# Adding the paired sums of two more chunks per tile by accumulating DMAs, and chunk 0's transfers issued earlier

## What was changed

Chunks 3 and 5 of each tile are treated like the even ones: ScalarE aligns the first sums, DMAs add them onto the second, and TensorE scores 4 sums of the chunk in place of 8. Their transfers are one of three steps and one of the last step alone, and they are issued behind the gathers of chunk v = n + 6. The last step's alignment is put between the second and the third relu wave of the next chunk's first step. `g_cross` covers all chunks, and the two semaphores are one per parity. The transfers of chunk 0 are issued behind the gathers of chunk 4 instead of those of chunk 6.

```diff
+def one_stream(n):
+    return n % 2 == 0 or n % CHUNKS in (3, 5)
+
+def streams_until(n):
+    return sum(one_stream(each) for each in range(n % 2, n, 2))
...
             def add_pairs(n):
-                for j in range(0, R, 2):
-                    steps = slice(high_slot(0, j), high_slot(0, j) + 2)
-                    pool.wait_ge(aligned, R * (n // 2) + j + 2)
-                    pool.wait_ge(sum_ready, SLOTS + PAIRED * (R * n + j + 2))
-                    pool.dma_start(high[:, steps, 1], high[:, steps, 0], accum_op=ALU.add).then_inc(added, 16)
+                for begin, end in ((0, R // 2), (R // 2, R)) if n % 2 == 0 else ((0, R - 1), (R - 1, R)):
+                    steps = slice(high_slot(n % 2, begin), high_slot(n % 2, begin) + end - begin)
+                    pool.wait_ge(aligned[n % 2], R * streams_until(n) + end)
+                    pool.wait_ge(sum_ready, SLOTS + PAIRED * (R * n + end))
+                    pool.dma_start(high[:, steps, 1], high[:, steps, 0], accum_op=ALU.add).then_inc(added[n % 2], 16)
...
                 gather_chunk(v)
-                if v >= ADDED_BEHIND and v % 2 == 0:
+                if v == TURNS_HELD:
+                    add_pairs(0)
+                elif v > ADDED_BEHIND and one_stream(v - ADDED_BEHIND):
                     add_pairs(v - ADDED_BEHIND)
-            for n in range(ALL_CHUNKS - ADDED_BEHIND, ALL_CHUNKS, 2):
-                add_pairs(n)
+            for n in range(ALL_CHUNKS - ADDED_BEHIND, ALL_CHUNKS):
+                if one_stream(n):
+                    add_pairs(n)
...
                 for w in range(WAVES):
+                    if w == HALVES and j == 0 and n % 2 == 0 and n > 0 and one_stream(n - 1):
+                        align(n - 1, R - 1)
...
-                    if n % 2 == 0 and j > 0:
+                    if j > 0 and one_stream(n):
                         align(n, j - 1)
-                    elif n % 2 == 1 and j == 0:
+                    elif j == 0 and n % 2 == 1:
                         align(n - 1, R - 1)
...
-                opening = 1 if n % 2 == 0 else 0
+                opening = 1 if one_stream(n) else 0
                 if opening == 1:
-                    pe.wait_ge(added, 16 * R // 2 * (n // 2 + 1))
+                    pe.wait_ge(added[n % 2], 32 * (streams_until(n) + 1))
```

More of the change, by code:

```diff
@@ L195, in build @@
         g_shift = sb("g_shift", [P, B // 2])
-        g_cross = sb("g_cross", [P, R * ALL_CHUNKS // 2])
+        g_cross = sb("g_cross", [P, R * ALL_CHUNKS])
         ids_sb = sb("ids_sb", [P, IDS + TILES + 2], I32)
@@ L274, in build @@
         sum_ready = sem("sum_ready")
-        aligned = sem("aligned")
-        added = sem("added")
+        aligned = [sem(f"aligned{i}") for i in range(2)]
+        added = [sem(f"added{i}") for i in range(2)]
         sign_ready = sem("sign_ready")
@@ L448, in _, with align @@
             act.sem_inc(hidden_ready, RING)
+            def align(n, j):
+                first = high[:, high_slot(n % 2, j), 0]
+                act.wait_ge(sum_ready, SLOTS + PAIRED * (R * n + j) + 1)
+                act.activation(first, first, ACT.Copy, scale=g_cross[:, R * n + j:R * n + j + 1]
+                               ).then_inc(aligned[n % 2], 1)
             def relu(s, n, k, j):
                 for w in range(WAVES):
+                    if w == HALVES and j == 0 and n % 2 == 0 and n > 0 and one_stream(n - 1):
+                        align(n - 1, R - 1)
                     pair, half, at_ring = w // HALVES, w % HALVES, 2 * wave_slot(n, j, w)
@@ L464, in relu @@
                         scale=g_size[:, at] if half else 1.0).then_inc(hidden_ready, 1)
[L466 to L471, removed]
             def copy_mix(u, slot):
@@ L605, in _ @@
                 dve.tensor_scalar(shift[:, pair], size[:, pair], bias[:, w:w + 1], None, ALU.mult).then_inc(g_step, 1)
-            of_even = g_sign[:].rearrange("p (n s j) -> p j n s", n=ALL_CHUNKS, j=PAIRED)[:, :, 0:ALL_CHUNKS:2]
-            dve.tensor_tensor(g_cross[:].rearrange("p (n s) -> p n s", s=R), of_even[:, 0], of_even[:, 1], ALU.mult
-                              ).then_inc(g_step, 1)
+            of_pair = g_sign[:].rearrange("p (s j) -> p j s", j=PAIRED)
+            dve.tensor_tensor(g_cross[:], of_pair[:, 0], of_pair[:, 1], ALU.mult).then_inc(g_step, 1)
             def multiply(s, m, tile_parity, parity):
```

## What the kernel has to compute

```python
e = jnp.stack([tbl_0[ids[:, 0]], ..., tbl_32[ids[:, 32]]], axis=1)          # 2048 x 33 x 128
row, col = np.triu_indices(33, k=1)
inner = e[:, row] * e[:, col]                                                # 2048 x 528 x 128
fm = jax.nn.relu(jnp.einsum('bpd,ad->bpa', inner, attn_W) + attn_b)
scores = jnp.einsum('ba,bpa->bp', gnn_feature, fm)
attn = jax.nn.softmax(scores, axis=1)
attn_output = jnp.einsum('bp,bpd->bd', attn, inner) * 100.0
h = jnp.concatenate([gnn_feature, attn_output, gnn_feature], axis=1)
h = jnp.maximum(h @ W_top1 + b_top1, 0.0)
h = jnp.maximum(h @ W_top2 + b_top2, 0.0)
y = h @ W_top3
```

## The kernel as it stood

| | before |
|---|---|
| median of 3 runs | 2226.26 us |
| the profiled execution's own time | 2227.06 us |
| its span in the trace | 2225.3 us |
| TensorE (PE) busy | 2192.2 us, 99% |
| VectorE (DVE) busy | 2094.1 us, 94% |
| ScalarE (ACT) busy | 1838.1 us, 83% |
| GpSimd (POOL) busy | 1208.2 us, 54% |
| chain that ended last | PE 92%, ACT 2%, issue 2%, POOL 2%, DMA 1% |
| queue 0 (gathers and accumulating transfers) | 103.85 MB, its packets 24.3% of the 16 DMA engines' span |

### One profiled run, no edit

The page is one execution under the profiler, slowest core; times in us unless marked ns, Lnnn a source line. Parts: engine busy times, 40 slices in busy tenths (PEclk is TensorE's granted clock), DMA queues, the critical chain, the costliest instruction groups (busy, mean ns, idle before and its releaser), DMA issues.

```text
span 2225.3 us, 93025 instructions
## 1 busy us (share of the span) xinstructions
PE 2192.2 (99%) x41204; PEld 1299.5 (58%) x41204; DVE 2094.1 (94%) x1923; ACT 1838.1 (83%) x2637; POOL 1208.2 (54%) x664
## 2 busy tenths in 40 slices
PE   8699999999999999999999999999999999999998
PEld 5355556555565555556555555655556555555654
DVE  7589999999999999999999999999999999999984
ACT  7488888888888888888888888888888888888882
POOL 8655655556465555655655465664655555575100
PEclk9899999999999999999999999999999999999999
DMA  5334334353443443344353443434344343433333
GB/s 176 80 72 97 80 86 102 81 111 77 98 96 73 99 95 92 80 95 101 72 114 87 89 93 82 102 85 103 81 92 96 82 100 85 100 81 84 81 71 94
DMA packets 160540, 203.81 MB, mean 92 GB/s; under 512 B 81780, under 2 KB 82436, under 8 KB 159492
## 3 DMA queue, kind: packets, MB, share of 16 engines
q0 software_dynamic: 51712, 103.85, 24.3%
q1 hardware_dynamic: 108420, 93.96, 14.6%
HBM read 83.44 MB, written 45.10 MB: 58 GB/s over the span
## 4 chain that ended last, share of the span: by engine, by line
PE 92%; ACT 2%; issue 2%; POOL 2%; DMA 1%; DVE 0%; SPq 0%; POOLq 0%; DVEq 0%
PE raw L796 78%; PE scores L812 8%; PE raw L765 3%; PE raw L747 2%; POOL x_turn L400 2%; PE raw L890 1%; ACT low L461 1%; ACT skewed L488 1%; PE raw L886 1%; ACT high L461 1%; DMA high<-high 0%; DMA weights_scratch<-folded 0%; ACT high L470 0%; DMA x_mix<-x_scratch 0%; DMA ids_sb<-in_ids 0%
## 5 line engine op out<-in xcount | busy, mean ns | idle before, releaser
L796 PE MATMUL raw<-products,attn_wt 128*32 128x264 f32 x32768 | 1854.8, 387 | 3.6 <-ACT xt L508 1.6
L796 PEld LDWEIGHTS raw<-products,attn_wt 128*32 128x32 f32 x32768 | 1070.7, 110 | 763.7 <-ACT low L461 16.5
L400 POOL DMA_INDIRECT x_turn<-in_tables,ids_sb x512 | 1019.7, 1992 | 360.6 <-PE raw L747 216.4
L617 DVE TENSOR_TENSOR products<-xt 128x2112 f32<-128x2112 f32 x512 | 1203.6, 2351 | 1.9 <-ACT xt L508 1.9
L461 ACT ACTIVATE low<-raw,small_sb 128x528 f32<-128x528 f32 x1024 | 716.3, 700 | 226.6 <-PE raw L796 208.9
L461 ACT ACTIVATE high<-raw,g_shift,g_size 128x528 f32<-128x528 f32 x1024 | 810.0, 791 | 108.3 <-PE raw L796 13.7
L636 DVE SCALAR_TENSOR_TENSOR high<-low,g_low,high 128x528 f32<-128x528 f32 x1024 | 744.7, 762 | 55.6 <-ACT high L461 54.5
L418 POOL DMA_DIRECT2D high<-high x128 | 163.5, 1281 | 434.5 <-ACT high L470 306.1
L812 PE MATMUL scores<-high,sign_col 128*32 128x264 f32 x3072 | 197.0, 390 | 19.3 <-DMA high<-high 19.3
L470 ACT ACTIVATE high<-high,g_cross 128x528 f32<-128x528 f32 x256 | 185.3, 724 | 0.0
L812 PEld LDWEIGHTS scores<-high,sign_col 128*32 128x32 f32 x3072 | 93.9, 110 | 83.7 <-issue 20.9
(11 more groups left out here) (59 smaller groups left out, 252.5 us busy)
## 6 DMA issues: line engine op xcount, KB each, us to landing
high<-high POOLq DMA_DIRECT2D x128, 528.0 KB
x_scratch<-x_turn SPq DMA_DIRECT2D x128, 256.0 KB, 3.5
x_mix<-x_scratch SPq DMA_DIRECT2D x128, 256.0 KB
x_turn<-in_tables,ids_sb POOLq DMA_INDIRECT x512
weights_scratch<-folded SPq DMA_DIRECT2D x16, 512.0 KB
w_rows<-weights_scratch SPq DMA_DIRECT2D x64, 128.0 KB, 3.7
layer_scratch<-xt SPq DMA_DIRECT2D x1, 3072.0 KB, 14.3
high<-layer_scratch SPq DMA_DIRECT2D x2, 1024.0 KB, 6.0
```

Of the source, the lines that this page charges most:

```text
L400: return pool.indirect_dma_start(out, None, table, bass.IndirectOffsetOnAxis(ap=ids_sb[:, at:at + 1], axis=0))
L617: dve.tensor_tensor(products[parity][:].rearrange("p (q s i) -> p q s i", q=Q, i=F), left, right, ALU.mult).then_inc(products_ready, 1)
L796: last = pe.matmul(raw[UNITS * q:UNITS * (q + 1), at_ring + c, 0:HALF], attn_wt[:, UNITS * w:UNITS * (w + 1)], products[j][:, at:at + HALF ...
```

## Measured

Run time went up by 9.1%.

| | before | after |
|---|---|---|
| median | 2225.17 us (4 runs, 2224.06 to 2226.29) | 2426.57 us (4 runs, 2423.01 to 2430.86) |
| ratio | | 1.0906, 95% interval 1.0891 to 1.0921 |
| profiled span | 2225.3 us | 2429.0 us |
| PE busy / idle in the span | 2192.2 / 33.1 us | 2229.6 / 199.4 us |
| PE's waits for accumulating transfers | 19.3 us, 1 wait | 184.7 us, 32 waits |

The account below looks back on a forecast made before the run. The prediction took TensorE as the bound and summed 2226 - 29 (scoring) - 18 (chunk 0's wait) + 144 (30 new waits) = 2323 us. It forecast 2320 us, range 2240 to 2370 us.

Parts of the forecast that it names:

- TensorE sets the pace, so a wait in front of it is paid in full: Whole kernel: TensorE is busy 99% of the span, about 33.1 us per pair of chunks, so nothing gives waits back.
- The scoring saves 29 us: Scoring matmuls: each chunk that goes over to one sum saves 0.92 us, times 32 chunks, 29 us.
- Chunk 0's transfers ahead of two chunks' gathers save most of the 19.3 us, say 18: Start of the kernel: issuing them earlier ends most of the one wait before chunk 0's scoring, 18 of 19.3 us.
- ScalarE's added alignments fit into its idle share: ScalarE: four more alignments per pair of chunks fit into its idle time, with no cost in the sum.
- Four gathers, one per VectorE step, stand in front, and the first transfer can go out 4.1 us before TensorE's need: GpSimd's queue, odd chunks: gathers take 3.3 us each, the last ends at 1074.5; TensorE wants the sums at 1078.9.
- The wait comes 30 times, in all tiles but the last: Odd chunks' scoring: no gathers are in the way in the last tile, which leaves 30 waits, 144 us.
- Each wait is 4.8 us (the term of 144 us): Before odd chunks' scoring: TensorE stands still by up to 5.4 us, estimated at 4.8 us; 30 waits add 144 us.
- A wait costs its own length and nothing more (the same term): Matmuls behind the 30 waits: the 144 us counted only standing time, with nothing for slower matmuls.
- The rival, that the gathers come out faster and no wait arises (2179 us): GpSimd's gathers speed up in VectorE's gaps, only savings stay: 2179 us; chance of faster by over 0.2%: 0.18.

## Looking back

### Why the prediction was wrong in size

The direction was right, and so was the wait in front of the scoring of chunks 3 and 5. What failed is the price of that wait: its length came out too short, and its effect on the matmuls behind it was put at nothing. The time of 2427 us lies above the range of 2240 to 2370 us, and the predicted loss of 94 us was 201 us.

**The main cause.** The new transfers of 1056 KB per odd chunk are issued behind four gathers, on average 4.2 us before TensorE wants the sums, and need 10.1 us to land and release it. TensorE, busy 99% of the time before, stands still 30 times for 6.0 us, and behind each such wait it starts at half clock (a granted clock of 0.50 in place of 1.00). With the odd transfers left out the kernel took 2183.8 us and spanned 2182.0; with them the span was 2429.0. Of those 247 us, 178 are waits and 68 are longer matmuls; against them stand 14 us saved in front of chunk 0's scoring and 28 us of scoring, which leaves a loss of about 200 us. With the same transfers issued ahead of the gathers it took 2231.2 us, and with a quarter of their bytes, issued as late as in the change, 2241.5 us (one run).

**TensorE sets the pace, so a wait in front of it is paid in full.** Right. The added waits (178.3 us) and the longer matmuls (67.6 us) make up the difference of the spans (247.0 us) within 1.1 us; nothing was given back.

**The scoring saves 29 us.** Right. With the odd transfers left out the scoring matmuls were busy for 168.9 us against 197.0, 28.1 us less. In the change itself this is hidden, since the scoring behind the 30 waits is at half clock: 195.5 us in all.

**Chunk 0's transfers ahead of two chunks' gathers save most of the 19.3 us, say 18.** Smaller: that part of the change alone took the wait to 5.1 us and the kernel from 2226.4 to 2213.0 us, so 14 us of wait. The transfers now go out right behind the gathers of chunk 4, at 49.8 us in place of 63.9, and no earlier.

**ScalarE's added alignments fit into its idle share.** Right: 93 us more of them (278.0 against 185.3 us), and with the odd transfers left out no loss was seen (2183.8 us).

**Four gathers, one per VectorE step, stand in front, and the first transfer can go out 4.1 us before TensorE's need.** Right: in mid-kernel the last three gathers came 3.6 us apart, and the lead was 3.8 us for chunk 3 and 4.5 for chunk 5, 4.2 on average of the 30.

**The wait comes 30 times, in all tiles but the last.** Right. In the last tile, where no gathers are left, the only wait for a transfer was 0.3 us.

**Each wait is 4.8 us (the term of 144 us).** This step failed first. The waits averaged (184.7 - 5.1 - 0.3) / 30 = 6.0 us. The start-up's pair of transfers took 9.5 us, which gives 5.4 us beside a lead of 4.1; the prediction went below that because single transfers in mid-kernel seemed quicker than half of the pair. Such a transfer ran almost alone: of the one issued at 1060.25 in the kernel before, the data moved from 1061.9 to about 1065, with only gathers beside it. The new ones fall together with the two loads and the store that the mixing and turning matmuls release, and with four gathers: from 1126.0 to 1133.6 the DMA share was 1.07, and from the first issue to the release it took 10.1 us on average where the prediction had 8.9. The wait came out 1.2 us longer, 35 us over the term. How much of the 10.1 us the other loads and stores make was not measured alone.

**A wait costs its own length and nothing more (the same term).** This step failed second, and worse: the slow matmuls behind a wait were put at nothing. The granted clock was 0.50 right behind all 30 waits, the 16 scoring records there took 1.99 us in place of 1.10, and the attention matmuls behind them were slower too: 67.6 / 30 = 2.3 us for each wait. The start of the kernel before showed it: behind the wait of 19.3 us the 16 records took 1.99 us and not 1.07, and the 128 attention matmuls behind them 9.19 us, where 128 of them took 7.30 in mid-kernel, together some 2.8 us.

```profile
75.07 9.19 PE L796 MATMUL raw<-products,attn_wt 128*32 128x264 f32 x128
...
1069.85 7.30 PE L796 MATMUL raw<-products,attn_wt 128*32 128x264 f32 x128
```

That the idleness is the cause was tried: with idle matmuls in the waits, the transfers as late as ever, the kernel took 2371.0 us in place of 2426.6, and its attention matmuls 1854.9 us in place of 1893.8. The Trainium skill, page "TensorE: Matmul & The Clock Gate", section "HAM oscillation — how this bites in real kernels", describes a kernel whose TensorE falls back to its low clock in every wait for a DMA and pays for the transition each time instead of once. The trace agrees: the clock was 0.50 behind each of the 30 waits.

Corrected, the sum is 2226 - 14 - 28 + 178 + 68 = 2430 us, beside a measured 2427 us. The 178 and 68 us are read from the runs, so this sum shows that the account is complete, and is no second forecast.

**The rival, that the gathers come out faster and no wait arises (2179 us), failed** because the gathers in front of the transfers came out no faster: in mid-kernel the last three of the four still took 3.3 us each. Its time was a fair floor: 2183.8 us with the odd transfers left out.

### What to carry to other kernels

Moving work off the engine that sets the pace gains nothing unless what replaces it lands in time, so work out the landing from the issuing engine's own queue (here four gathers in front) and from what else the DMA engines carry in that stretch. Price a repeated wait of several microseconds on TensorE at its length plus the slow matmuls behind it, and look for that second part behind any wait that the profile already has. When the two halves of a change touch different places, time them apart: here one half was a gain of 13 us inside a loss of 201.

### What the runs showed of the hardware

**The clock after a wait.** Behind every one of the 30 waits of 4.7 to 7.2 us the granted clock was 0.50, and the first 16 scoring records took 1.99 us. With the transfers ahead of the gathers, waits of 0.3 to 2.0 us left the same records at 1.10 us. With a quarter of the bytes most waits of 1.0 to 2.7 us did so too, but not all: behind waits of 1.98, 2.03 and 2.08 us the records took 1.68, 1.32 and 1.39 us.

**Two kinds of issue beside VectorE.** In the kernel before, a gather's issue on GpSimd took 0.94 us in the start-up, where no product ran, but 3.3 us beside the products: one began at 1067.58, the product ran from 1067.68 to 1070.03, and the issue ended at 1070.85. A plain accumulating transfer issued at 1060.25 took 1.22 us although a product ran from 1060.30.

```profile
62.93 0.94 POOL L400 DMA_INDIRECT x_turn<-in_tables,ids_sb  x1 [0.31 <-issue]
...
1067.58 3.27 POOL L400 DMA_INDIRECT x_turn<-in_tables,ids_sb  x1 [0.30 <-issue]
1067.68 2.35 DVE L617 TENSOR_TENSOR products<-xt 128x2112 f32<-128x2112 f32 x1
```

The Trainium skill, page "SBUF — State Buffer", section "Who interferes with whom", says that a `tensor_tensor` with both inputs in SBUF contends with what GpSimd reads, and infers that it leaves the generation of descriptors alone. For the plain transfer the trace agrees (1.22 us); the gather, which also reads its row numbers from SBUF, ended 0.8 us after the product. That the reading of the row numbers is what waits was not tried.

**How long accumulating transfers take.** Two of them, 792 and 264 KB, needed 10.1 us from the first issue to TensorE's start with the change, on average of 30, and 9.0 us in the one looked at when issued ahead of the gathers.
